# Message passing and mixture of experts: eight routing parts, a ring of twelve result pairs, seven answer buffers, another order of SyncE's tail

## What was changed

`PART_PAIRS` goes from six parts to eight, with fewer pairs at the end: by `groups_of` 154 groups (19, 25, 23, 23, 21, 17, 15, 11), 126 in the loop and 28 in the tail. The results use a ring of 12 pairs that lies over the gathered rows, so it is loaded once the last tile is summed; before they had four pairs of their own. The answers have seven buffers where there were four. SyncE reloads a result pair's place four stores later than it stored it, and in the tail it handles the results of a step ahead of the next group's loads. `finals_by`, the number of pairs finished by tail step n, is 39 at the end of the 28 groups where it was 36.

```diff
--- before.py
+++ after.py
@@ -114,7 +114,7 @@
 
 
     GT = 256
-    PART_PAIRS = [6, 10, 10, 10, 8, 5]
+    PART_PAIRS = [6, 9, 8, 8, 7, 5, 4, 2]
     PARTS = [(sum(PART_PAIRS[:i]), sum(PART_PAIRS[:i + 1])) for i in range(len(PART_PAIRS))]
     assert PARTS[-1][1] == PAIRS
 
@@ -141,8 +141,9 @@
         STEP_GROUPS.append(list(range(g, g + m)))
         g += m
     TAIL_GROUPS = list(range(g, GROUPS))
-    RING, YR = 16, 4
+    RING, YR, OR = 16, 7, 12
     assert max(PART_PAIRS) + LATER + 2 <= RING
+    assert all(p % RING == 0 or p % RING > 2 * YR for p in range(*PARTS[-1]))
 
     def part_of(p):
         return next(i for i, (a, b) in enumerate(PARTS) if a <= p < b)
@@ -222,12 +223,14 @@
         tok_ring = U[:, 0:RING * 2 * D].rearrange("p (r d) -> p r d", d=D)
         rec, row_word = carve(U[:, 0:RING * 2 * D], [((TILES * CPT, 2), i32), ((TILES * CPT,), i32)])
         y_ring = U[:, 2 * D:2 * D + YR * 4 * D].rearrange("p (r d) -> p r d", d=D)
-        (src_row, row_f, edge_w, gathered, onehot_w, xpair, norm, tokT, W1g, W2g, b2g, b1g, xs, xT, hT, ysb, out_ring) = carve(
+        (src_row, row_f, edge_w, gathered, onehot_w, xpair, norm, tokT, W1g, W2g, b2g, b1g, xs, xT, hT, ysb) = carve(
             U[:, RING * 2 * D:ARENA], [
             ((TILES * CPT,), i32), ((TILES * CPT,), f32), ((TILES * CPT,), i32),
             ((2 * CPT, D), f32), ((2 * CPT, P), f32), ((4, D), f32), ((2, D), f32), ((2 * KD, P), f32),
             ((2 * KD, H), f32), ((2 * KH, D), f32), ((2, D), f32), ((2, KH), f32), ((4, D), f32), ((KD, GT), f32),
-            ((KH, GT), f32), ((4, D), f32), ((2 * YR, D), f32)])
+            ((KH, GT), f32), ((4, D), f32)])
+        out_ring = gathered[:, 0:2 * OR, :]
+        assert OR <= CPT
         edge_wf = edge_w.bitcast(f32)
 
         KM = 2 * MAXT
@@ -276,7 +279,8 @@
         s_xT_ps, s_xT, s_h_ps, s_h, s_y_ps, s_y = map(sem, "s_xT_ps s_xT s_h_ps s_h s_y_ps s_y".split())
         s_ld1, s_ld2, s_y_st = map(sem2, "s_ld1 s_ld2 s_y_st".split())
 
-        s_fetch_ld, s_fetched, s_out_st = ([sem(f"{name}{r}") for r in range(YR)] for name in ("s_fetch_ld", "s_fetched", "s_out_st"))
+        s_fetched = [sem(f"s_fetched{r}") for r in range(YR)]
+        s_fetch_ld, s_out_st = ([sem(f"{name}{r}") for r in range(OR)] for name in ("s_fetch_ld", "s_out_st"))
         s_out = sem("s_out")
 
         def hold(engine, semaphore, value):
@@ -305,9 +309,7 @@
 
         def finals_by(n):
 
-            early = min(3 * n // 2, TAKES_FIRST)
-            late = max(0, (3 * n - 35) // 2)
-            return min(early + late, PARTS[-1][0])
+            return min(max(0, min((3 * n - 1) // 2, TAKES_FIRST), (3 * n - 6) // 2), PARTS[-2][0])
 
         def halves(groups):
             k = ceil_div(len(groups), 2)
@@ -364,7 +366,7 @@
             load_round0(1, 1, True)
             ZPR = 3
             zeroing = GROUPS // 2
-            assert GROUPS % 2 == 0 and ROUNDS0 == 25 and zeroing <= (ROUNDS0 // 2 - 1) * 2 * ZPR + 8
+            assert GROUPS % 2 == 0 and ROUNDS0 == 25 and zeroing <= (ROUNDS0 // 2 - 1) * 2 * ZPR + 16
             with sp.Fori(1, ROUNDS0 // 2) as i:
                 for h in range(2):
                     load_round0(i * 2 + h, h, False)
@@ -443,15 +445,15 @@
 
             def load_final(j):
 
-                r = j % YR
+                r = j % OR
                 sp.wait_ge(s_res_st[j % 2], 16 * (j // 2 + 1))
-                if j >= YR:
-                    sp.wait_ge(s_out_st[r], 16 * (j // YR))
+                if j >= OR:
+                    sp.wait_ge(s_out_st[r], 16 * (j // OR))
                 sp.dma_start(out_ring[:, 2 * r:2 * r + 2, :], res_tiles[:, 2 * j:2 * j + 2, :]).then_inc(s_fetch_ld[r], 16)
 
             def store_final(j):
 
-                r = j % YR
+                r = j % OR
                 sp.wait_ge(s_out, j + 1)
                 if j == LAST_PAIR:
                     sp.dma_start(out[(TILES - 2) * P:(TILES - 1) * P, :], out_ring[:, 2 * r, :]).then_inc(s_out_st[r], 16)
@@ -476,24 +478,26 @@
             for g in TAIL_GROUPS[:2]:
                 load_up(g)
                 load_down(g)
-            for j in range(YR):
+            sp.wait_ge(s_agg, TILES)
+            for j in range(OR):
                 load_final(j)
             store_residual(LAST_PAIR)
+            STORED = 4
 
             def finish_pairs(a, b):
                 for j in range(a, b):
                     store_final(j)
-                    if j + YR < PAIRS:
-                        load_final(j + YR)
+                    if OR <= j + OR - STORED < PAIRS:
+                        load_final(j + OR - STORED)
             for n in range(TAILS):
+                finish_pairs(finals_by(n), finals_by(n + 1))
                 if n + 2 < TAILS:
                     load_up(TAIL_GROUPS[n + 2])
                     load_down(TAIL_GROUPS[n + 2])
-                finish_pairs(finals_by(n), finals_by(n + 1))
             finish_pairs(finals_by(TAILS), PAIRS)
-            for r in range(YR):
-                uses = ceil_div(PAIRS - r, YR)
-                sp.wait_ge(s_out_st[r], 16 * uses + (16 if LAST_PAIR % YR == r else 0))
+            for r in range(OR):
+                uses = ceil_div(PAIRS - r, OR)
+                sp.wait_ge(s_out_st[r], 16 * uses + (16 if LAST_PAIR % OR == r else 0))
 
 
         @block.gpsimd
@@ -1028,13 +1032,13 @@
 
             def final(j):
 
-                r = j % YR
-                dve.wait_ge(s_fetch_ld[r], 16 * (j // YR + 1))
+                r, f = j % YR, j % OR
+                dve.wait_ge(s_fetch_ld[f], 16 * (j // OR + 1))
                 dve.wait_ge(s_fetched[r], 64 * (j // YR + 1))
                 for k in range(2):
                     for t in range(2):
                         n = LAST if j == LAST_PAIR and t == 1 else P
-                        o = out_ring[0:n, 2 * r + t, :]
+                        o = out_ring[0:n, 2 * f + t, :]
                         ins = v.scalar_tensor_tensor(o, y_ring[0:n, 4 * r + 2 * t + k, :],
                                                      gate[0:n, k, 2 * j + t:2 * j + t + 1], o, ALU.mult, ALU.add)
                     if k == 0:
```

## The program it belongs to

```python
edge_index = jnp.stack([src, dst])
x = x + gnn(layernorm(x), edge_index, edge_weight, W, b)        # segment_sum(edge_vals * (H @ W)[col], row) + b
x = x + ffn(layernorm(x), gamma, beta, Wr, br, W1, b1, W2, b2)
# ffn: xn = layernorm(x) * gamma + beta; top_vals, top_idx = top_k(xn @ Wr + br, 2); w = softmax(top_vals)
#      y = sum over the two experts of w * (gelu(xn @ W1[e] + b1[e]) @ W2[e] + b2[e])
```

## The kernel as it stood

| What | Value |
|---|---|
| Time, median of 3 | 3635.37 us (3632.08 to 3639.43) |
| Time of the profiled execution | 3637.52 us |
| Its span | 3635.8 us |
| TensorE matmul busy | 2556.5 us (70%) |
| VectorE busy | 1691.1 us (47%) |
| ScalarE busy | 620.3 us (17%) |
| GpSimd busy | 2363.3 us (65%) |
| DMA, mean over the span | 167 GB/s |
| Mean granted TensorE clock | 0.838 of full speed |

### One profiled run, no edit

How to read it: one execution, slowest core, us unless ns; L and a number is a source line. 1 busy time by engine, 2 the same in 40 slices (tenths; PEclk the granted TensorE clock), 3 DMA queues, 4 the chain that set the end, 5 groups by cost and what they waited for, 6 DMA issues and landing times.

```text
span 3635.8 us, 42167 instructions
## 1 busy us (share of the span) xinstructions
PE 2556.5 (70%) x13306; PEld 2181.9 (60%) x13306; DVE 1691.1 (47%) x4278; ACT 620.3 (17%) x1546; POOL 2363.3 (65%) x2396
## 2 busy tenths in 40 slices
PE   4888883444537777558888558987579885986763
PEld 3666673333426666447777447876468774875652
DVE  9888897333423444424444333444324443333233
ACT  1444431000001111101111111111112121121110
POOL 1333335777777777777777777777777777746346
PEclk8888887677768888779998779998789997998886
DMA  3444412333345565456665456565367654767776
GB/s 125 150 150 150 150 57 53 106 116 116 116 151 173 185 191 171 126 159 203 194 194 167 127 180 196 185 208 160 120 194 237 203 174 148 221 200 244 225 241 211
DMA packets 413580, 606.81 MB, mean 167 GB/s; under 512 B 66764, under 2 KB 315043, under 8 KB 413395
## 3 DMA queue, kind: packets, MB, share of 16 engines
q0 software_dynamic: 112288, 299.43, 27.7%
q1 hardware_dynamic: 250277, 255.65, 22.1%
q10 hardware_dynamic: 50830, 49.51, 4.0%
HBM read 461.01 MB, written 143.37 MB: 166 GB/s over the span
## 4 chain that ended last, share of the span: by engine, by line
POOL 55%; issue 20%; DMA 9%; PE 9%; DVE 4%; SPq 2%; ACT 1%; ACTq 0%; POOLq 0%; DVEq 0%
POOL U L573 49%; POOL expert_in L585 5%; DMA edge_lists<-listed,list_at 4%; DMA out<-U 4%; PE ps L1251 3%; PE ps L1284 2%; PE ps L1403 2%; PE ps L1261 1%; DMA U<-in_b_cols 1%; PE ps L1390 1%; DVE U L778 1%; PE ps L1249 0%; POOL U L613 0%; DMA U<-expert_in 0%; ACT U L1129 0%
## 5 line engine op out<-in xcount | busy, mean ns | idle before, releaser
L573 POOL DMA_INDIRECT U<-features,U x1862 | 1798.1, 966 | 573.5 <-issue 567.0
L1348 PE MATMUL ps<-U 128*128 128x256 f32 x3724 | 983.2, 429 | 717.5 <-DMA U<-features,U 717.4
L1348 PEld LDWEIGHTS ps<-U 128*128 128x128 f32 x3724 | 808.0, 219 | 880.6 <-DMA U<-features,U 692.4
L1403 PE MATMUL ps<-U 128*128 128x256 f32 x2240 | 530.0, 390 | 8.2 <-ACT U L1188 8.0
L1390 PE MATMUL ps<-U 128*128 128x256 f32 x2240 | 508.4, 379 | 2.8 <-DVE U L934 2.8
L881 DVE TENSOR_SCALAR U<-iota_row,U 128x128 f32<-128x128 f32 x1862 | 487.4, 361 | 15.3 <-PE ps L1348 14.2
L1403 PEld LDWEIGHTS ps<-U 128*128 128x128 f32 x2240 | 428.6, 197 | 71.7 <-ACT U L1188 12.4
L934 DVE COPY U<-ps 128x512 f32<-128x512 f32 x140 | 96.8, 691 | 800.0 <-PE ps L1236 799.9
L1390 PEld LDWEIGHTS ps<-U 128*128 128x128 f32 x2240 | 423.6, 189 | 65.7 <-DVE U L934 5.3
L527 POOL DMA_INDIRECT edge_lists<-listed,list_at x128 | 183.9, 1437 | 418.7 <-issue 340.8
L1188 ACT ACTIVATE U<-ps,U 128x256 f32<-128x256 f32 x560 | 235.2, 471 | 1200.1 <-PE ps L1390 1200.1
(11 more groups left out here) (161 smaller groups left out, 1760.8 us busy)
## 6 DMA issues: line engine op xcount, KB each, us to landing
U<-in_W SPq DMA_DIRECT2D x188, 512.0 KB, 4.2
expert_in<-zeros SPq DMA_DIRECT2D x70, 512.0 KB, 6.3
U<-expert_in SPq DMA_DIRECT2D x140, 256.0 KB
expert_out<-U ACTq DMA_DIRECT2D x140, 256.0 KB, 4.2
U<-features,U POOLq DMA_INDIRECT x1862
residual<-U SPq DMA_DIRECT2D x49, 256.0 KB, 5.0
U<-residual SPq DMA_DIRECT2D x49, 256.0 KB, 3.2
U<-in_x SPq DMA_DIRECT2D x25, 500.0 KB
```

The lines of the kernel that those rows point to most:

```text
L573: q.indirect_dma_start(out=gathered[:, s * CPT + c, :], out_offset=None, in_=features[:, :], in_offset=bass.IndirectOffsetOnAxis(ap=src_ro ...
L1348: last = mm(ps[:, AGG + s, 0:D], onehot_w[:, s * CPT + c, :], gathered[:, s * CPT + c, :], start=(c == 0), stop=(c == CPT - 1))
L1403: last = mm(ps[:, YB, j * D:(j + 1) * D], hT[:, k, j * P:(j + 1) * P], W2g[:, KH * h + k, :], start=(k == 0), stop=(k == KH - 1))
```

## A guess before measuring

It took GpSimd to pace the loop and SyncE's waits for landings to limit the tail, then DMA. 3635 - 64 (30 groups) - 26 (end) + 5 (loop) = 3550 us, between 3500 and 3595.

## Measured

The edit saved 2.4% of the run time.

The kernel after took 3548.5 us (median of 4 runs, 3542.9 to 3558.0), the kernel before 3634.4 us (median of 4, 3632.1 to 3639.4): a ratio of 0.9764, 95% interval 0.9740 to 0.9789. It is 86 us faster. The profiled execution took 3545.8 us, with a span of 3544.1 us.

A forecast was written before the change was run, and what follows sets the result against it.

The forecast's parts named there:

- The loop hides the new groups: Pair loop: GpSimd paces it at 48 us a step against TensorE's 47, so most of the 14 new groups hide.
- the 5 us: Pair loop: allowance for TensorE arriving late, plus 5 us in the sum.
- 12 more sends: Pair loop: it grows by 15 us for these, given back in the tail, so they cancel.
- The steps of four groups: Pair loop: nine such steps where it had three, each 232 matmuls, 47 us of TensorE.
- The 30 groups: Tail behind the loop: without SyncE's waits for landings, 10 us a group for 12.1, 300 us not 364: minus 64.
- The next limit is DMA: Tail: 3.0 MB a group, from 12.1 us at about 250 GB/s, takes 8.8 us at 345 GB/s.
- loads that land late: Tail: allowance that takes the 8.8 us a group from DMA to 10 us.
- The end: After the last matmul: 53 us for 13 pairs becomes 27 us for 10, two awaiting the last answers: minus 26.
- The way to end slower: DMA near 250 GB/s, TensorE missing GpSimd's pace: 8 us more in nine steps, about 3680 us; slower had chance 0.05.

## Looking back

### Why the prediction was right

**What decided.** The kernel went from 3634.4 to 3548.5 us. Some 67 of these 86 us come from SyncE no longer waiting for a result's store to land before it reloads that place. In the kernel before these waits were 179.8 us behind the loop, 45 of them; 35, 147.2 us, fell while the last 30 expert groups ran, with the expert loads behind them in SyncE's one order. With nothing but the ring of twelve result pairs and its late reload put into the kernel before, it took 3568.4 us (ratio 0.9821, 0.9801 to 0.9841), and the 30 groups went at 9.8 us each in place of 12.1. With nothing but this wait put back into the changed kernel, they went at 13.0 us in place of 9.9, and it took 3636.0 us, the time of before (ratio 1.0002, 0.9993 to 1.0012). The rest is the end: behind the last matmul the changed kernel needs 26.7 us where it was 55.3, and the ring alone did not bring this (55.1). Between the profiles of the kernel with the ring alone and of the changed kernel lie 21.2 us: 28.4 less at the end, against 5.3 us by which the 30 groups begin later and 1.9 by which they take longer. The Trainium skill, "DMA: Bandwidth & Descriptors", section "Anatomy of one DMA — SWDGE (gpsimd) path", says that "DMA engines do not wait on semaphores", the waiting being done by the issuing sequencer before dispatch; the trace agrees for SyncE's queue: with the wait put back, a reload came 5.73 us after its store and the next group's loads only behind it.

**The loop hides the new groups (right, but the 5 us held by luck).** The prediction said that GpSimd keeps its pace of 48 us a step with 47 us of TensorE work below it, that 12 more sends lengthen the loop by 15 us and are given back in the tail, and that TensorE arrives 5 us late. The pace held: GpSimd's gathers had 573.6 us of idle time, 573.5 before, and the first of the 30 groups began 4.4 us later. But TensorE did not arrive late. It began the sums of the last tile 5.8 us after the last gather was issued, 6.7 us in the kernel before. The 4.4 us come from the gathers: only four of the 12 sends stand ahead of the last one, which was issued 5.2 us later; the other eight follow it directly, while TensorE is still busy with the last tile. The steps of four groups were also miscounted: by `STEP_GROUPS` there are 12 where there were 6; nine and three are those at the end of the loop.

**The 30 groups (right in size, wrong in what limits them next).** The prediction had 10 us a group for 12.1, minus 64 us; it was 9.9, minus 67.5 us. But the step that reads "The next limit is DMA" fell, and with it the 8.8 us that it derived from 250 and 345 GB/s. With half the answer rows left out the tail moved 264 GB/s instead of 310, and its groups went no faster (10.1 us). The 250 GB/s were also those of one 50 us window; from 3250 to 3500 us the kernel before moved 232 GB/s. That 8.8 and the 1.2 us for "loads that land late" came so near together is in part luck, as the first was too large (TensorE needs 8.1 us a group) and the second too small (1.8 us a group lay above that). Of these 53 us in the 30 groups 31 are waits for loads that landed late, 10 are one wait for the last norm, 3 are a wait of the count of the last part, and the rest is mostly the lower clock right after such waits (16 matmuls behind a wait of 2.73 us took 5.31 us, where they otherwise took 3.63). Whether the lateness comes from when SyncE may issue (64.4 us of waits for a free W2 place, with the next group's loads behind them) or from landing times of 5 to 6 us was not tried.

**The end (right in size, without a working).** The prediction took 53 us from the last matmul to the last store in the kernel before and estimated 27 us for ten pairs in place of 13, minus 26. By the same measure it was 24.5 us, minus 28.6 (to the end of the span 26.7 against 55.3). Its reason, the number of pairs, is only a part: with ten pairs left and five answer buffers in place of seven the end was 37.1 us. In the kernel before with the ring alone, where 13 pairs were left with four buffers, it was 55.1. How much of the 18 us between these two is the three pairs, how much the fifth buffer and how much the new order was not tried.

**The way to end slower did not come.** It had DMA staying near 250 GB/s and TensorE missing GpSimd's pace in the steps with four groups. DMA went to 310 GB/s from 3250 to 3500 us, and GpSimd kept its pace in those steps (37.8 to 38.1 us busy of 50, as before).

**What the parts gave.** Six parts or eight, both with five buffers, took 3554.5 and 3556.9 us, with equal ratios. The two more buffers that the last part of two pairs allows took the median to 3548.5 us, within overlapping intervals; the profile shows 10 us less at the end. The old order of loads and results cost 3 us, not told apart either. So of the 86 us some 67 are the ring's, some 14 come with the later schedule, the fifth buffer and the order together, and 6 are left for everything that the eight parts bring, which these runs don't separate from zero.

### What to carry to other kernels

Where one queue issues both the loads of the critical path and a store with a reload of the same place, price each wait for a landing with all that stands behind it in that queue: here they were 4.2 to 4.4 us each, 35 to 37 of them ahead of expert loads; taking them out of the kernel before gained 67 us, and putting them back into the changed kernel cost 87. Give the ring some places more than it has stores in flight and reload a few stores late; memory of a stage that has ended (here the gathered rows) is enough. Twelve places and four stores were the only values tried. The wait itself has to stay: the Trainium skill, "DMA: Bandwidth & Descriptors", section "Two DMAs through the same engine are not ordered", says that only the completion semaphore orders a DMA behind another. No run here was made without it; it was moved four stores back, where it no longer shows among SyncE's waits.

### What the runs showed of the hardware

- The DMA share is not a measure of bytes. It was 0.94 at 310 GB/s and, with half the answer rows left out, 0.90 at 264 GB/s in the same 250 us, at nearly the same pace (9.9 and 10.1 us a group), and the share of the queue with the other loads and stores (q1) went up from 62.2% to 67.3% when the queue of the gathers (q0) moved 10.15 MB in place of 19.98.
- Cutting a gather of answers from 128 to 64 rows saved next to nothing of GpSimd's time: the median instruction went from 946 to 908 ns.
- A tail at 13.0 us a group and a tail at 9.9 have the same end: with the wait put back, the last matmul came 91 us later and the end behind it took 26.9 us against 26.7. Stage by stage the sums add up.
